# A new order of the engines' steps in a fused conditional MoE, linear attention and FFN kernel

## Chip, cores and metric

The kernel runs on one core of a Trainium2 chip. The metric is the device time of one execution in microseconds, taken on the chip; the median of several runs is compared.

## What is computed

The input x has 2 x 512 tokens of width 128 (N = 1024, D = 128), and `cond_8` is 2 x 8. Cut to what matters:

```python
# 1. conditional MoE on x: per batch the two best of 8 experts by cond_8, plus a shared expert
def mlp(x, g, u, d): return (gelu_tanh(x @ g) * (x @ u)) @ d          # 128 -> 512 -> 128
m = mlp(x, shared) + sum(w[b, e] * mlp(x, skill[e]) for e in top2(softmax(cond_8[b])))

# 2. an encoder layer with linear attention on m, 16 heads of 64, 64 features
q, k, v = m @ Wq, m @ Wk, m @ Wv
qf = exp(q @ proj - |q|^2/2 - max over features) + eps
kf = exp(k @ proj - |k|^2/2 - max over everything) + eps
num = qf @ (kf.T @ v);  den = qf . sum(kf);  attn = (num / den) @ Wo
o1 = layernorm(m + attn)
x1 = x + layernorm(o1 + elu(o1 @ W1 + b1) @ W2 + b2)

# 3. on x1[0] a masked linear map c2 (weights mixed by cond_8), then 8 FFN experts
z = x1 @ (sum_g cond_8[0, g] * weight[g] * mask).T + bias
y = sum_e coef[token, e] * (gelu(z @ w1[e]) @ w2[e])                  # 128 -> 512 -> 128
return x1 + y + bias
```

## The kernel before

Activations lie transposed, features on partitions and 512 tokens of one batch along the free axis. Weights that need more than one pass are split into a high and a low part: ScalarE copies the weight as fp32r into the ring `wring` (step `w_split` on ScalarE, L603), and GpSimd (numbers 1 to 13) or VectorE (0 and 14 to 21) writes the rest beside it (L548, L956). A product then takes three matmuls, low by high, high by low, high by high (`mm3`, L712 to L714). fp32 matmuls (L753, L914 and others) run as two passes each in the trace.

**The order is a table.** Each engine but SyncE runs a loop over the steps that `ORDER` lists for it, and a name with a number means the same step on every engine: each does its share of it. So `c_in 7` is two `mm3` on TensorE, a GELU on ScalarE and a product on VectorE. Engines meet through semaphores alone; an engine whose step waits holds up all that stands behind it in its list. The core of the loop:

```python
for part in ORDER[engine].split(","):
    name, numbers = part.split()
    first, _, last = numbers.partition("-")
    for i in range(int(first), int(last or first) + 1):
        yield name, i
```

The steps, in the order of the data:

- `router`, `route`: the two best experts of each batch. SyncE reads their numbers (L481) and starts the chosen experts' transfers, and behind the first expert's those for the fold: projT twice, wvT, wo, wqT, wkT (L492 to L496).
- `x_split`: x in two parts.
- `c_in 0-23`: gate and up products of six passes of four blocks (shared expert for both batches, then four chosen ones), GELU, product. `c_out 0-23`: the down product (L753). `c_in i` on VectorE needs `c_out i-4` done, on TensorE `c_in i-2` through VectorE.
- `fold_vo 0-3`: Wv by Wo, head by head, 8 matmul passes each (L763); `fold_vo 0` waits for all six fold transfers. `fold_m 0-3`: Wk and Wq by proj (L773).

```python
if i == 0:
    pe.wait_ge(d_fold, 96)
```

- `y 0-1` and `y_tok 0-1`: the sum m, in two parts, and by tokens.
- `k_proj 0-7`, `q_proj 0-7`: per 128 tokens, 12 matmuls on TensorE for two halves; ScalarE squares (`sq`) and for q copies (`qf`); VectorE makes sums and maxima by head; GpSimd subtracts (L560 for k, two half tiles L575 for q). q's matmuls use three banks in turn and wait for ScalarE to have read them.
- `k_max 0-2`: the maximum over all of k: VectorE, TensorE (L809), VectorE, TensorE (L812), VectorE. `k_exp` (ScalarE) needs it. `k_sum 0-1` (GpSimd, L569): three adds, the sum of exp over a batch.
- `ks 0-1`: that sum over tokens (L829), then on VectorE as `ksB` (L1034). `g 0-1`: exp(k) by m (L822). `kvo 0-1`: by the folded weights (L838).
- `q_exp 0-7`: exp on ScalarE, then on GpSimd times `ksB` (L581); `q_den` on VectorE: the denominators, and qf divided by them; `q_tr` transposes the result (L718); `attn` (L857) and `attn_sum` end attention. `x_bias` (VectorE, L1017 and L1018) adds biases to x and is needed only by `ln_out 1` and 3.
- `ln_stat`, `ln_norm`, `ln_out` (0, 1 for batch 0, 2, 3 for batch 1): the layernorms; rsqrt on GpSimd (L597), four `tensor_scalar` on VectorE (L1090), transposes (L718), scaling (L1102, L1099). `w1`, `elu`, `w2`, `enc_sum`: the encoder's FFN.
- `c2 0`: the masked map (L884) and its split into two parts on VectorE (L1119, L1121). `f_in 0-31`, `f_out 0-31`: the 8 FFN experts, four blocks each (L712 to L714, L914, for the last expert L909); `f_in 0` waits for c2. `f_sum`, `f_coef`, `f_base`: the weighted sum.

Of the kernel before, what the change touches and what calls it, by code (L numbers as in the profile page):

```python
# [74 lines left out]

ORDER = {
    "tensor": """
        c_in 0-1, c_out 0, c_in 2-3, c_out 1, c_in 4-6, c_out 2-6, c_in 7-8, c_out 7, c_in 9-10, fold_vo 0, c_out 8,
        fold_vo 1-3, c_in 11, c_out 9-10, c_in 12-13, c_out 11-12, c_in 14-15, c_out 13-14, c_in 16-19, fold_m 0-1,
        c_out 15-17, c_in 20, c_out 18, c_in 21-22, c_out 19-20, c_in 23, y_tok 0, c_out 21-23, k_proj 0-3, fold_m 2-3,  # L80
        k_proj 4-7, k_max 0, y_tok 1, k_max 1, q_proj 0-3, ks 0, g 0, q_proj 4, q_tr 0, kvo 0, q_tr 1, attn 0-1, q_tr 2,
        q_proj 5, q_tr 3, attn 2, ks 1, attn 3, g 1, ln_norm 0, w1 0-3, w2 0-3, q_proj 6-7, ln_norm 1, q_tr 4, c2 0,
        f_in 0, kvo 1, f_in 1-2, f_out 0-1, f_in 3-4, f_out 2, f_in 5, f_out 3, f_in 6-7, f_out 4, q_tr 5, attn 4,
        q_tr 6, f_in 8, f_out 5, f_in 9, f_out 6-7, f_in 10-11, f_out 8-9, q_tr 7, f_in 12-13, attn 5-7, f_out 10-13,
        f_in 14-15, ln_norm 2, f_in 16-17, w1 4-5, f_in 18, f_out 14-15, f_in 19-20, f_out 16, f_in 21, w1 6-7,
        f_out 17-20, f_in 22, w2 4, f_out 21, f_in 23, w2 5-7, f_in 24-25, f_out 22-24, f_in 26-27, f_out 25,
        f_in 28-29, f_out 26-27, f_in 30-31, ln_norm 3, f_out 28-31""",
    "scalar": """
        router 0, c_in 0, w_split 0-1, c_in 1-3, w_split 2-3, c_in 4-10, fold_vo 0-2, w_split 4, c_in 11, w_split 5-7,
        c_in 12-18, fold_vo 3, c_in 19, fold_m 0, w_split 8-10, y 0, w_split 11, c_in 20, w_split 12, c_in 21, fold_m 1,  # L90
        c_in 22-23, w_split 13, k_proj 0-1, y 1, k_proj 2-3, fold_m 2-3, k_proj 4-6, exp_table 0, k_proj 7, k_exp 0-1,
        q_proj 0, k_exp 2-3, q_proj 1-3, q_exp 0, k_exp 4-7, q_exp 1-3, g 0, q_proj 4, q_tr 0, kvo 0, q_tr 1-2,
        q_proj 5, q_tr 3, q_exp 4, g 1, w1 0-2, elu 0-1, w1 3, elu 2-3, q_proj 6, w_split 14, q_proj 7, w_split 15-17,
        q_exp 5-6, f_in 0, q_tr 4, f_in 1, w_split 18, f_in 2, w_split 19-20, f_in 3-4, kvo 1, f_in 5-7, q_exp 7,
        q_tr 5, f_in 8-11, q_tr 6-7, f_in 12-16, w_split 21, w1 4, f_in 17-18, w1 5, f_in 19, elu 4, f_in 20-21, w1 6-7,
        elu 5-7, f_in 22-31""",
    "vector": """
        router 0, x_split 0, route 0, c_in 0, w_split 0, c_in 1-2, x_split 1, c_in 3-21, c2_acc 0-1, fold_m 0, c_in 22,
        c2_acc 2-4, c_in 23, moe_coef 0, fold_m 1, y_tok 0, c2_acc 5-6, k_proj 0-3, fold_m 2-3, k_proj 4-7, k_max 0-2,
        y_tok 1, c2_acc 7, q_proj 0-3, ks 0, q_den 0-3, x_bias 0, attn_sum 0, q_proj 4, attn_sum 1, q_proj 5, ks 1,  # L100
        attn_sum 2-3, ln_stat 0, q_den 4, ln_norm 0, ln_out 0, w1 0-2, elu 0-1, w1 3, elu 2-3, enc_sum 0, ln_stat 1,
        q_proj 6, ln_norm 1, w_split 14, ln_out 1, w_split 15-16, c2 0, f_base 0, q_proj 7, q_den 5, w_split 17,
        f_sum 0, q_den 6, w_split 18-19, q_den 7, attn_sum 4, f_sum 1, attn_sum 5-7, ln_stat 2, w_split 20, ln_norm 2,
        f_sum 2, ln_out 2, w1 4-5, f_sum 3, elu 4, w1 6, elu 5, w1 7, elu 6-7, w_split 21, f_sum 4, enc_sum 1,
        ln_stat 3, ln_norm 3, f_coef 0-1, f_sum 5, f_coef 2, ln_out 3, f_coef 3, f_sum 6-7""",
    "gpsimd": """
        w_split 1-3, c2_mask 0, w_split 4-12, y 0-1, k_proj 0-7, w_split 13, k_sum 0, q_proj 0-3, q_exp 0-3, k_sum 1,
        q_proj 4-5, q_exp 4, ln_stat 0, ln_tok 0, ln_stat 1, q_proj 6-7, q_exp 5-7, ln_stat 2, ln_tok 1, ln_stat 3""",
}


# [1071 lines left out]
```

## Time and profile before

| | us |
|---|---|
| median of three runs | 241.6 (240.5 to 242.62) |
| the profiled execution | 242.07 |
| its span, first to last instruction | 240.3 |
| TensorE busy | 225.9 |
| VectorE busy | 155.7 |
| ScalarE busy | 130.1 |
| GpSimd busy | 98.1 |

The profile is of one execution. PE is TensorE's matmuls, DVE VectorE, ACT ScalarE, POOL GpSimd, SP SyncE; L12 is line 12 of the kernel. A matmul's end is modelled and overlaps the next one's start, so the distance between starts tells the pace: 0.23 us for a matmul of 512 columns in one pass, 0.43 for each pass of an fp32 one. Idle time in square brackets stands with what ended it.

### The profile page before, as it was taken

The page shows a single profiled execution, that of the slowest core. Times are in us where ns is not written, and L with a number is a line of the kernel's source. Part 1 is how long each engine was busy: PE and PEld are TensorE (multiplying, and loading weights), DVE is VectorE, ACT ScalarE, POOL GpSimd, SP SyncE. Part 2 cuts the span into 40 slices and gives each one's busy share as a digit, 9 for nine tenths or more (in the row PEclk, how much of TensorE's full clock was granted, in tenths as well). Part 3 has the DMA queues.
Part 4 walks back from the last instruction along what each step waited for, and adds up shares of the span by engine and source line. Part 5 has one row for each costly group of instructions (what it writes and reads, how often), then busy time and mean ns, then how long its engine had stood idle before and what let it go on. Part 6 is the DMA issues. An engine that isn't in the chain of part 4 may idle for free.

```text
span 240.3 us, 3166 instructions
## 1 busy us (share of the span) xinstructions
PE 225.9 (94%) x1029; PEld 159.0 (66%) x1029; DVE 155.7 (65%) x314; ACT 130.1 (54%) x208; POOL 98.1 (41%) x74
## 2 busy tenths in 40 slices
...
GB/s 148 98 233 232 318 268 177 41 4 45 44 3 0 3 0 0 0 0 3 241 112 3 33 0 257 137 0 3 0 44 0 48 0 44 6 42 0 0 0 87
DMA packets 16960, 16.06 MB, mean 67 GB/s; under 512 B 1304, under 2 KB 13592, under 8 KB 16816
## 3 DMA queue, kind: packets, MB, share of 16 engines
...
q8 instruction: 8, 0.13, 0.2%
q14 instruction: 8, 0.07, 0.1%
...
## 4 chain that ended last, share of the span: by engine, by line
PE 71%; DVE 14%; POOL 8%; issue 4%; DMA 2%; ACT 1%; SPq 0%; POOLq 0%; ACTq 0%
PE bank L712 11%; PE bank L714 11%; PE bank L713 11%; PE bank L914 10%; PE bank L753 9%; POOL qf L575 3%; PE bank L878 3%; PE bank L857 3%; PE bank L822 3%; PE bank L870 3%; PE bank L718 2%; DVE dpair L1045 2%; POOL kfs L569 2%; DMA lg<-in_cond 2%; PE bank L763 2%
## 5 line engine op out<-in xcount | busy, mean ns | idle before, releaser
L712 PE MATMUL bank<-xy,wring 128*128 128x512 f32 x76 | 40.1, 527 | 1.7 <-issue 1.7
L603 ACT ACTIVATE qf<-bank 128x512 f32<-128x512 f32 x40 | 23.9, 598 | 30.0 <-PE bank L714 27.1
L603 ACT ACTIVATE hs<-bank 128x512 f32<-128x512 f32 x32 | 19.0, 597 | 27.1 <-PE bank L714 24.3
L714 PE MATMUL bank<-xy,wring 128*128 128x512 f32 x76 | 30.1, 396 | 0.0
L713 PE MATMUL bank<-xy,wring 128*128 128x512 f32 x76 | 30.1, 395 | 0.0
L548 POOL TENSOR_TENSOR wring<-fbuf,wring 128x512 fp32r<-128x512 f32 x13 | 16.8, 1317 | 28.8 <-ACT wring L603 28.8
L965 DVE SCALAR_TENSOR_TENSOR hs<-bank,rt_w,qf 128x512 f32<-128x512 f32 x16 | 12.0, 750 | 25.6 <-PE bank L714 22.3
L712 PE MATMUL bank<-wring,xy 128*128 128x512 f32 x64 | 26.4, 412 | 1.9 <-ACT sq L603 1.2
L603 ACT ACTIVATE sq<-bank 128x512 f32<-128x512 f32 x32 | 19.1, 597 | 16.0 <-PE bank L714 14.0
L914 PE MATMUL bank<-hs,dring 128*128 128x512 f32 x56 | 26.5, 592 | 0.0
L714 PE MATMUL bank<-wring,xy 128*128 128x512 f32 x64 | 25.0, 391 | 0.0
L713 PE MATMUL bank<-wring,xy 128*128 128x512 f32 x64 | 25.0, 390 | 0.0
L597 POOL TENSOR_TENSOR rstd<-veps,nhalf 128x4 f32<-128x4 f32 x4 | 4.5, 1113 | 45.9 <-DVE veps L1081 45.9
L753 PE MATMUL bank<-hs,dring 128*128 128x512 f32 x48 | 22.7, 595 | 0.3 <-DVE hs L965 0.3
L581 POOL TENSOR_TENSOR prod<-qf,ksB 128x1024 f32<-128x1024 f32 x8 | 19.2, 2425 | 7.3 <-ACT qf L603 7.1
L712 PEld LDWEIGHTS bank<-xy,wring 128*128 128x128 f32 x76 | 14.3, 188 | 11.0 <-issue 8.2
L575 POOL TENSOR_TENSOR qf<-qf,qmd 128x512 f32<-128x512 f32 x16 | 16.5, 1049 | 12.0 <-DVE qmd L1028 12.0
L713 PEld LDWEIGHTS bank<-xy,wring 128*128 128x128 f32 x76 | 14.4, 189 | 7.4 <-issue 5.5
L560 POOL TENSOR_TENSOR kf<-kf,kdiag 128x1024 f32<-128x1024 f32 x8 | 15.1, 1910 | 4.0 <-DVE kdiag L1002 4.0
L714 PEld LDWEIGHTS bank<-xy,wring 128*128 128x128 f32 x76 | 14.4, 189 | 3.3
L712 PEld LDWEIGHTS bank<-wring,xy 128*128 128x128 f32 x64 | 12.0, 188 | 5.7 <-ACT sq L603 1.8
L857 PEld LDWEIGHTS bank<-kvo,fbuf 128*128 128x128 f32 x128 | 14.8, 192 | 1.2 <-issue 1.1
...
## 6 DMA issues: line engine op xcount, KB each, us to landing
...
kf<-in_wvT SPq DMA_DIRECT2D x1, 512.0 KB, 6.1
```

Source lines behind the costliest of these rows:

```text
L548: g.tensor_tensor(block(key, 1), arrival(i)[0], block(key, 0).bitcast(F32), ALU.subtract).then_inc(s_w, 1)
L560: g.tensor_tensor(heads(kf[:, i, :]), heads(kf[:, i, :]), per_head(kdiag[:, i, :], H), ALU.subtract).then_inc(s_karg, 1)
L575: g.tensor_tensor(q, q, per_head(qmd[:, i, u * HH:(u + 1) * HH], HH), ALU.subtract).then_inc(s_qarg, 1)
L581: g.tensor_tensor(prod[:, i % 2, :], qf[:, i % 4, :], ksB[:, :], ALU.mult).then_inc(s_prod, 1)
L603: return nc.scalar.activation(out, in_, f, **k)
L712: mm(out, lhs(1), rhs(0), start=start, stop=False)
L713: mm(out, lhs(0), rhs(1), start=False, stop=False)
L714: return mm(out, lhs(0), rhs(0), start=False, stop=stop)
L753: mm(ybank[b][:, :], down[:, i % C * P:(i % C + 1) * P], hs[:, i % HBUF, :], start=(k is None and i % C == 0), stop=(i + 1 == last_down[b] ...
L857: ins = mm(bank[6 + i % 2][:, 0:P], qT[:, a, j * P:(j + 1) * P], kvo[:, a * P:(a + 1) * P], start=(a == 0), stop=(a == PAIRS - 1))
L914: mm(bank[2 + e % 2][:, :], w2e[:, c * P:(c + 1) * P], hs[:, i % HBUF, :], start=(c == 0), stop=(c == C - 1)).then_inc(s_y2, 1)
L965: v.scalar_tensor_tensor(out=hs[:, i % HBUF, :], in0=up[i % 2][:, :], scalar=1.0 if k is None else rt_w[:, b, k:k + 1], in1=gl[:, i % 2, : ...
```

## The change

Only the table `ORDER` is new. Each list holds the same steps as before, in another order; operations, operands, buffers and waits stay. SyncE has no list, and its order stays. The table's rows are shown by what they do, apart from the two beginnings below; all line numbers after the table grow by three.

```diff
     "tensor": """
-        c_in 0-1, c_out 0, c_in 2-3, c_out 1, c_in 4-6, c_out 2-6, c_in 7-8, c_out 7, c_in 9-10, fold_vo 0, c_out 8,
+        c_in 0-1, c_out 0-1, c_in 2-3, c_out 2, c_in 4-6, c_out 3-6, fold_vo 0, c_in 7, fold_vo 1, c_in 8, c_out 7,
...
     "gpsimd": """
-        w_split 1-3, c2_mask 0, w_split 4-12, y 0-1, k_proj 0-7, w_split 13, k_sum 0, q_proj 0-3, q_exp 0-3, k_sum 1,
-        q_proj 4-5, q_exp 4, ln_stat 0, ln_tok 0, ln_stat 1, q_proj 6-7, q_exp 5-7, ln_stat 2, ln_tok 1, ln_stat 3""",
+        w_split 1-5, c2_mask 0, w_split 6-12, y 0-1, w_split 13, k_proj 0-7, k_sum 0, q_proj 0-2, q_exp 0, q_proj 3,
+        q_exp 1-3, k_sum 1, q_proj 4-5, q_exp 4, ln_stat 0, ln_tok 0, ln_stat 1, q_proj 6, q_exp 5-6, q_proj 7, q_exp 7,
+        ln_stat 2, ln_tok 1, ln_stat 3""",
```

Other moves that matter, each on all engines that share the step unless one is named. `fold_m 2-3` go ahead of `k_proj`, which then runs through; on TensorE `q_proj 0` goes ahead of `k_max 0`. On TensorE `kvo 0` and `q_tr 0` go ahead of `q_proj 4`, and `attn 0` and 1 stand apart with `q_tr 2` between them. On VectorE `x_bias` goes from behind `q_den 3` to behind `ln_stat 0`; `q_den 4` goes from ahead of `ln_norm 0` to behind `f_base`, beside `q_den 5`; `w_split 14` goes ahead of `enc_sum 0`, and `w_split 15` and 16 go from ahead of `c2` to behind it. On ScalarE `q_exp 5` goes from behind `q_proj 7` to ahead of it, and `elu 4-7` stand together. On TensorE `q_tr 4` goes from ahead of `c2 0` to behind `f_in 5`, and `ln_norm 3` from ahead of `f_out 28` to ahead of `f_in 29`.

**TensorE, about the fold.** L712 to L714 (before) and L715 to L717 (after) are `c_in`, L753 and L756 `c_out`, L763 and L766 `fold_vo`. Before:

```order
L712 MATMUL bank<-xy,wring 128x512 [waits s_w]
L713 MATMUL bank<-xy,wring 128x512
L714 MATMUL bank<-xy,wring 128x512
L763 MATMUL bank<-kf 128x128 [waits d_fold]
L763 MATMUL bank<-kf 128x128 x3
L753 MATMUL bank<-hs,dring 128x512 [waits s_h,d_dn1]
L763 MATMUL bank<-kf 128x128 x4
L763 MATMUL bank<-kf 128x128 [waits s_voev]
```

After:

```order
L756 MATMUL bank<-hs,dring 128x512 [waits s_h,d_dn0] x4
L766 MATMUL bank<-kf 128x128 [waits d_fold]
L766 MATMUL bank<-kf 128x128 x3
L715 MATMUL bank<-xy,wring 128x512 [waits s_h,s_wv]
L716 MATMUL bank<-xy,wring 128x512
L717 MATMUL bank<-xy,wring 128x512
L715 MATMUL bank<-xy,wring 128x512 [waits s_w]
L716 MATMUL bank<-xy,wring 128x512
L717 MATMUL bank<-xy,wring 128x512
L766 MATMUL bank<-kf 128x128 x4
```

The first `fold_vo` with its wait for `d_fold` stood behind `c_in 10` and now follows `c_out 6`; four `c_in` and a `c_out` that were ahead of it are now behind it.

**TensorE, about the maximum over keys.** L809 to L812 (after: L812 to L815) are `k_max`, L718 (L721) `y_tok 1`, the `wring,xy` rows `k_proj` and `q_proj`. Before:

```order
L714 MATMUL bank<-wring,xy 128x512
L809 MATMUL bank<-ident,kmx 1x128 [waits s_yk,s_m,s_kmx1]
L718 MATMUL bank<-ident,yT 128x128 [waits s_m,s_yh]
L718 MATMUL bank<-ident,yT 128x128 x3
L812 MATMUL bank<-kmx,minus 128x1 [waits s_kmx]
L712 MATMUL bank<-wring,xy 128x512 [waits s_m,s_sq,s_w,s_y]
```

After:

```order
L717 MATMUL bank<-wring,xy 128x512
L715 MATMUL bank<-wring,xy 128x512 [waits s_sq,s_m,s_w]
L716 MATMUL bank<-wring,xy 128x512
L717 MATMUL bank<-wring,xy 128x512
L715 MATMUL bank<-wring,xy 128x512 [waits s_sq]
L716 MATMUL bank<-wring,xy 128x512
L717 MATMUL bank<-wring,xy 128x512
L812 MATMUL bank<-ident,kmx 1x128 [waits s_yk,s_m,s_kmx1]
L721 MATMUL bank<-ident,yT 128x128 [waits s_m,s_yh]
L721 MATMUL bank<-ident,yT 128x128 x3
L815 MATMUL bank<-kmx,minus 128x1 [waits s_kmx]
L715 MATMUL bank<-wring,xy 128x512 [waits s_qc]
```

All of `q_proj 0`, which stood behind `k_max 1`, now stands ahead of `k_max 0` (its second half is seen here); what follows `k_max 1` is `q_proj 1`.

**GpSimd, about ln_norm 1.** L597 (L600) is `ln_stat`, L586, L591 and L594 (L589, L594 and L597) `ln_tok`, L575 (L578) `q_proj`, L581 (L584) `q_exp`. Before:

```order
L597 TENSOR_TENSOR rstd<-veps,nhalf 128x4 [waits s_ve]
L586 TENSOR_TENSOR kfs<-kfs 128x128 [waits d_rows]
L591 TENSOR_TENSOR kfs<-tbuf,kfs 128x512 [waits s_n]
L594 TENSOR_TENSOR kfs<-kfs 128x512 [waits s_ok,s_lnr]
L597 TENSOR_TENSOR rstd<-veps,nhalf 128x4 [waits s_ve]
L575 TENSOR_TENSOR qf<-qf,qmd 128x512 [waits s_qmd] x4
L581 TENSOR_TENSOR prod<-qf,ksB 128x1024 [waits s_den,s_ksev,s_qexp] x3
L597 TENSOR_TENSOR rstd<-veps,nhalf 128x4 [waits s_ve]
```

After:

```order
L600 TENSOR_TENSOR rstd<-veps,nhalf 128x4 [waits s_ve]
L589 TENSOR_TENSOR kfs<-kfs 128x128 [waits d_rows]
L594 TENSOR_TENSOR kfs<-tbuf,kfs 128x512 [waits s_n]
L597 TENSOR_TENSOR kfs<-kfs 128x512 [waits s_ok,s_lnr]
L600 TENSOR_TENSOR rstd<-veps,nhalf 128x4 [waits s_ve]
L578 TENSOR_TENSOR qf<-qf,qmd 128x512 [waits s_qmd] x2
L584 TENSOR_TENSOR prod<-qf,ksB 128x1024 [waits s_den,s_ksev,s_qexp] x2
L578 TENSOR_TENSOR qf<-qf,qmd 128x512 [waits s_qmd] x2
L584 TENSOR_TENSOR prod<-qf,ksB 128x1024 [waits s_den,s_ksev,s_qexp]
L600 TENSOR_TENSOR rstd<-veps,nhalf 128x4 [waits s_ve]
```

`q_exp 5` and 6 stood behind all four half tiles of `q_proj 6` and 7 and now stand between the two.

## Rows read from the trace of the kernel before

**Rows 1.** Windows: stretch, length, busy of PE, PEld, DVE, ACT, POOL; granted clock, DMA.

```profile
10.00:90.00 80.00, 80.00 (x341) 58.59 (x340) 43.83 (x85) 36.52 (x65) 31.33 (x22) 1.00 0.39 105
90.50:137.10 46.60, 41.98 (x232) 31.05 (x231) 38.73 (x77) 32.80 (x50) 39.91 (x25) 1.00 0.13 49
137.10:166.00 28.90, 23.54 (x99) 14.67 (x100) 23.85 (x53) 15.97 (x25) 9.52 (x8) 1.00 0.25 84
170.00:237.00 67.00, 66.88 (x306) 46.46 (x303) 40.89 (x76) 37.87 (x58) 12.69 (x8) 1.00 0.07 20
```

**Rows 2.** TensorE's timeline, 88 to 101: start, duration, instruction, [idle before, what ended it].

```profile
90.28 0.39 PE L714 MATMUL bank<-wring,xy 128*128 128x512 f32 x1
92.13 0.27 PE L809 MATMUL bank<-ident,kmx 128*1 128x128 f32 x1 [1.47 <-DVE kmx L1007]
...
95.48 0.50 PE L712 MATMUL bank<-wring,xy 128*128 128x512 f32 x1 [0.72 <-POOL wring L548]
...
100.41 0.50 PE L712 MATMUL bank<-wring,xy 128*128 128x512 f32 x1 [1.18 <-ACT sq L603]
```

**Rows 3.** TensorE's timeline at g 1.

```profile
137.19 7.10 PE L822 MATMUL bank<-kf,yk 128*128 128x512 f32 x16 [0.40 <-DVE ksB L1034]
```

**Rows 4.** TensorE's timeline from ln_norm 1 to f_in 0.

```profile
161.54 0.66 PE L718 MATMUL bank<-ident,tbuf 128*128 128x128 f32 x4 [1.39 <-DVE tbuf L1090]
162.04 1.04 PE L718 MATMUL bank<-ident,qf 128*128 128x128 f32 x8
...
165.84 0.61 PE L712 MATMUL bank<-xy,wring 128*128 128x512 f32 x1 [1.68 <-issue]
```

**Rows 5.** GpSimd's timeline in attention.

```profile
95.73 2.42 POOL L569 TENSOR_TENSOR kfs<-kf 128x1024 f32<-128x1024 f32 x1 [0.30 <-ACT kf L603]
...
103.79 8.06 POOL L575 TENSOR_TENSOR qf<-qf,qmd 128x512 f32<-128x512 f32 x8
111.80 9.40 POOL L581 TENSOR_TENSOR prod<-qf,ksB 128x1024 f32<-128x1024 f32 x4
```

**Rows 6.** SyncE's timeline, the issue of wkT.

```profile
15.91 2.59 SPq L496 DMA_DIRECT2D kf<-in_wkT  x1
```

**Rows 7.** DMA issues: count, size of one, median us from issue to landing.

```profile
kf<-in_wkT SPq DMA_DIRECT2D x1, 512.0 KB, 9.8
```

**Rows 8.** TensorE's timeline, c_out 2 to 6, c_in 8, fold_vo 0.

```profile
17.91 4.45 PE L753 MATMUL bank<-hs,dring 128*128 128x512 f32 x10
...
23.59 0.39 PE L712 MATMUL bank<-xy,wring 128*128 128x512 f32 x1
...
24.97 1.02 PE L753 MATMUL bank<-hs,dring 128*128 128x512 f32 x2
...
28.68 1.16 PE L763 MATMUL bank<-kf 64*128 64x128 f32 x8
```

**Rows 9.** Windows, 166 to 170.

```profile
166.00:168.00 2.00, 2.00 (x11) 1.25 (x12) 1.97 (x5) 0.66 (x2) 0.39 (x1) 0.50 0.03 8
168.00:170.00 2.00, 2.00 (x28) 2.00 (x24) 0.88 (x3) 0.92 (x2) 1.66 (x3) 0.64 0.00 0
```

**Rows 10.** VectorE's timeline, x_bias's second half and ln_norm 0.

```profile
126.24 2.60 DVE L1018 TENSOR_SCALAR xT<-xT,vec 128x512 f32<-128x512 f32 x1
...
143.04 1.11 DVE L1090 TENSOR_SCALAR tbuf<-tbuf,mv,rstd 128x128 f32<-128x128 f32 x4
```

**Rows 11.** GpSimd's timeline, a half tile of q_proj 6, q_exp 5 to 7.

```profile
159.78 1.11 POOL L575 TENSOR_TENSOR qf<-qf,qmd 128x512 f32<-128x512 f32 x1 [0.34 <-DVE qmd L1028]
...
170.00 4.72 POOL L581 TENSOR_TENSOR prod<-qf,ksB 128x1024 f32<-128x1024 f32 x2
181.82 2.72 POOL L581 TENSOR_TENSOR prod<-qf,ksB 128x1024 f32<-128x1024 f32 x1 [7.10 <-ACT qf L603]
```

**Rows 12.** VectorE's timeline, ln_norm 1 and w_split 18 and 19.

```profile
159.65 1.84 DVE L1090 TENSOR_SCALAR tbuf<-tbuf,mv,rstd 128x128 f32<-128x128 f32 x4
...
181.63 3.47 DVE L956 TENSOR_TENSOR wring<-kf,wring 128x512 fp32r<-128x512 f32 x2
```

More of the change, by code:

```diff
@@ L77 @@
     "tensor": """
-        c_in 0-1, c_out 0, c_in 2-3, c_out 1, c_in 4-6, c_out 2-6, c_in 7-8, c_out 7, c_in 9-10, fold_vo 0, c_out 8,
[L79 to L87, printed above, removed]
@@ L88 @@
-    "scalar": """
[L89 to L96, printed above, removed]
@@ L97 @@
-    "vector": """
[L98 to L105, printed above, removed]
+        c_in 0-1, c_out 0-1, c_in 2-3, c_out 2, c_in 4-6, c_out 3-6, fold_vo 0, c_in 7, fold_vo 1, c_in 8, c_out 7,
@@ new lines @@
+        fold_vo 2-3, c_in 9, c_out 8, c_in 10-12, c_out 9, fold_m 0-1, c_out 10-11, c_in 13-14, c_out 12-13, c_in 15-16,
+        c_out 14-16, c_in 17-20, y_tok 0, c_in 21, c_out 17, c_in 22-23, fold_m 2, c_out 18-19, fold_m 3, c_out 20-23,
+        k_proj 0-7, q_proj 0, k_max 0, y_tok 1, k_max 1, q_proj 1-3, ks 0, g 0, kvo 0, q_tr 0, q_proj 4, q_tr 1, attn 0,
+        q_tr 2, attn 1, q_proj 5, q_tr 3, attn 2, ks 1, attn 3, g 1, ln_norm 0, w1 0-3, w2 0-3, q_proj 6-7, ln_norm 1,
+        c2 0, f_in 0, kvo 1, f_in 1, f_out 0, f_in 2, f_out 1, f_in 3-4, f_out 2, f_in 5, q_tr 4, f_in 6-7, q_tr 5,
```

24 lines of the change are left out of this document (added).

## Prediction

> **What bounds the kernel now.** I read the windows first. From 10 to 90 us TensorE is busy throughout, and from 170 to 237 for 66.9 of 67; its idle time lies between, 4.6 us from k_proj to g 1 and 5.4 from g 1 to f_in 0 [rows 1]. In the full stretches steps may change places for nothing, but a wait put before any step costs its full length. The timeline then shows what ended the idle time. After k_proj, which issues its last matmul at 90.28 and is through with it at 90.5, TensorE waits until 92.13 for the maximum over keys, 0.72 for a low part of wq from GpSimd (95.48), and 1.18 for ScalarE's squares (100.41) [rows 2]. The rest is small pieces, until g 1 begins at 137.19, released by VectorE's ks 1 [rows 3]. The second idle stretch ends with the chain ln_norm 1, ln_out 1, c2, f_in 0: 1.39 and 1.68 of waiting [rows 4]. GpSimd is busy for 39.9 of the 46.6 us from k_proj to g 1 [rows 1] and without a break from 103.79 past 121 [rows 5], so attention is set by the chain k_exp, k_sum, q_proj, q_exp, q_den as much as by TensorE.
>
> **Part 1, the fold of wv and wo put forward.** fold_vo 0 waits for 96 counts of d_fold, that is six transfers; the last is wkT. SyncE issues it at 15.91 and it lands 9.8 later, at 25.7 [rows 6, 7]. SyncE's order is not changed, and it starts these transfers behind the router, whose place is kept too, so they land at 25.7 again. Before, fold_vo 0 stood behind c_in 10, at 28.68, and found them landed. Now it stands behind c_out 6. Before, c_out 2 to 6 ran from 17.91 as ten passes of 0.43 and ended at 22.2 [rows 8]; the start may gain a few tenths, as c_out 1 now fills a short wait ahead of c_in 2, and I take 0.2. So TensorE stands from 22.0 to 25.75, 3.75 us, with c_in 7 and all later steps queued behind fold_vo 0, and with ScalarE, VectorE and GpSimd waiting for those. Up to 90 TensorE was full, so nothing there takes the wait in: k_proj ends 3.5 later. One c_in step (1.38, from 23.59 to 24.97 [rows 8]) less or more ahead of the wait gives the bounds, 2.1 and 4.9; I take 3.5.
>
> **Part 2, the clock after that wait.** Before, the granted clock fell once: after the two waits of 1.39 and 1.68, with some 3 us of work between them, it stood at half (1.2 of 2.4 GHz) from 166 for 2 us and for 1.4 of the next two [rows 4, 9]. The wait of 1.47 at 92.13 brought no fall [rows 1, 2]. A pause of 3.75 in one piece is longer than any of these, so I expect a fall. A low stretch of 3.4 us loses 1.7 if TensorE works throughout it, and less if part of it lies in the wait: 0 to 1.7, and I take 1.2. The Trainium skill ("TensorE: Matmul & The Clock Gate", "HAM oscillation — how this bites in real kernels") says that waits for data in which TensorE idles set its clock back, and that each such wait pays for it anew; the fall at 166 agrees, and by the rule the sum would hold the full 1.7 here.
>
> **Part 3, from k_proj to g 1.** Times are from k_proj's end. k_max 0 now stands behind q_proj 0 (twelve matmuls of 0.23, 2.7 us), which hides the wait for the maximum; w_split 13 is made ahead of k_proj, which takes the 0.72 away. But the maximum itself comes later: k_max 0 at +2.7 instead of +1.6. GpSimd's k_sum, which began 3.6 after k_max 0 (92.13, 95.73), begins at +6.3 instead of +5.2 and, with 8.1 as before, ends at +14.4 [rows 2, 5]. Only six half tiles of q_proj (1.0 each) stand ahead of q_exp 0, not eight; with its 2.35 it ends at +22.7 instead of +23.7. q_proj 3 (2.0), now behind it, holds q_exp 1 to 3 up, so VectorE's q_den 3 ends at +36.0; before, it was done ahead of x_bias's second half, at 126.24 or +35.7 [rows 10]. Then x_bias is gone from VectorE's way to ks 1; its second half took 2.60 and both some 3.0 [rows 10]. From x_bias's second half to g 1 there were 11.0 us, of which 2.6 go: +44.4. TensorE by its own steps (k_exp 0 to 3 still stop two q_proj steps, for 1.2 and 1.4; kvo 0, no longer covered by q_proj 4, waits 0.9 for G) comes to g 1 at +44.6. Before, it was 137.19 less 90.5, +46.7 [rows 3]. Gain 2.1; bounds 0.5 (if the 1.1 that GpSimd starts later and the half us of q_den both reach g 1) and 4.6 (all of TensorE's idle time there [rows 1]). x_bias lands in front of ln_norm 0, where g 1's 7.1 on TensorE cover it [rows 3]; uncovered it would cost up to 2.6. On ScalarE the ELU steps are gathered, where it has room: nothing.
>
> **Part 4, q_exp 5 beside ln_norm 1.** GpSimd now runs q_exp 5 right behind q_proj 6; before, it came behind q_proj 7, at 170.00 [rows 11]. ScalarE's q_exp 5 is moved forward with it, so its input is ready. ln_norm 1 is four instructions on VectorE. They took 1.84 and not 1.11 as in ln_norm 0, because the second sat out GpSimd's half tile of q_proj 6 at 159.78 [rows 10 to 12]. When that half tile ends, the second instruction gets through; q_exp 5 has been waiting since and comes ahead of the third. The trace has this pattern: two w_split on VectorE at 181.63 took 3.47, because q_exp 7 got in between them at 181.82 and ran 2.72 [rows 11, 12]. q_exp takes 2.36 (170.00: two in 4.72), so ln_norm 1 ends 2.4 later, and ln_out 1, c2 and f_in 0 follow it one by one. Bounds 0 and 2.5; I take 2.4. The Trainium skill ("SBUF — State Buffer", "Who interferes with whom") calls this an exclusive lock: a GpSimd instruction and a VectorE instruction in a two-port mode, or with two inputs in SBUF, shut each other out for a whole instruction, and the one that comes first wins. The stretched instructions agree; by the rule the sum is the same where q_exp 5 comes first and 2.4 less where ln_norm 1's third instruction does.
>
> **Part 5, from c2 on.** q_tr 4 (eight transposes from 162.04, 0.87 of TensorE) filled the wait for ln_out 1 and cost nothing [rows 4]. It now stands behind f_in 5, where TensorE is full, and costs its 0.87; leaving it out ahead of c2 saves nothing, since c2 waits for ln_out 1 anyway. w_split 14 to 16, taken out of VectorE's way to c2, lay beside ln_norm 1's transposes and c2's matmul: nothing. If ScalarE's q_tr 4 and 5 hold up two gelus of f_in, it is 1.5; if q_tr 4 finds a gap, 0. I take 0.9.
>
> **Sum.** The profiled execution took 242.07, its span 240.3 and 1.8 around it. +3.5 +1.2 -2.1 +2.4 +0.9 = +5.9 makes 248.0 on that execution; the median of the runs is 241.6, 0.5 below it, so 247.5. A measurement of this kernel tells about 1% from no change, so faster is below 239.2 and slower above 244.0.
>
> **Rivals.** (a) ln_norm 1's third instruction gets ahead of q_exp 5: 247.5 less 2.4 is 245.1, and 243.9 if the clock holds as well. For it, the two requests come within tenths of a us of each other; against it, the pair at 181.63. (b) Attention gives all its idle time back, because k_exp no longer stops q_proj: a gain of 4.6 from k_proj to g 1, with neither the clock nor the port paid, gives 241.6 +3.5 -4.6 +0.9 = 241.4, not slower; it decides from a gain of 4.4. Against it, GpSimd's 39.9 of 46.6. (c) There is no wait at fold_vo 0, since the transfers land by 22: 247.5 less 3.5 and 1.2 is 242.8, and 240.4 without the port's 2.4. It needs landings 3.7 earlier than the trace's. (d) The clock falls a second time or for longer ahead of f_in 0, where the wait is longer now and q_tr 4 no longer lies in it: another 1.7 to 2.5, 249.2 to 250. By the rule of the Trainium skill named in part 2 this is what happens.
>
> **Chances and range.** The forecast 0.48 (its own range 245.5 to 249), (a) 0.28, (b) 0.05, (c) 0.06, (d) 0.13. The range's low end takes in (a) with a steady clock, the high end (d): 243.4 to 250. Faster 0.03, the best of (b) and (c); within 1% 0.16, the rest of these and (a) with a steady clock; slower 0.81.
>
> **What would show it.** Right: TensorE has one gap of 3 to 4 us from about 22, ended by wkT's DMA, with the granted clock at half in it or right behind it; k_proj ends near 95; g 1 begins 44 to 45 after that; ln_norm 1's four instructions take about 4 us, with q_exp 5 ahead of the third; f_in 0 begins near 171. Wrong: fold_vo 0 without a gap (part 1, and with it the sign), g 1 as far behind k_proj as before (part 3), or ln_norm 1 in 1.8 (part 4).

## The result, and the profile after

The changed kernel takes 252.0 us (median of 6 executions, 249.2 to 253.2) against 240.9 for the kernel before on the same chip: ratio 1.0404, 95% interval 1.0363 to 1.0446, slower. The forecast was 247.5, its range 243.4 to 250.0. The profiled execution took 252.5, with a span of 250.7 and a mean granted clock of 0.96 (before: 242.07, 240.3, 0.99). Executions of the changed kernel differ by how long TensorE stays at the lower clock, 0.959 to 0.972 in the mean, which moves the time by some 3 us; so the terms below are taken from stretches of single profiled executions, the verdicts from medians.

TensorE's waits from 22 to 26 us, after (engine, line, released by; us in total, times, longest):

```profile
PE bank L766 <- DMA kf<-in_wkT: 3.4, 1, 3.4
```

TensorE's timeline behind it (start, duration, instruction, idle before):

```profile
21.68 0.59 PE L756 MATMUL bank<-hs,dring 128*128 128x512 f32 x1
25.69 2.00 PE L766 MATMUL bank<-kf 64*128 64x128 f32 x8 [3.42 <-DMA kf<-in_wkT]
27.62 0.79 PE L715 MATMUL bank<-xy,wring 128*128 128x512 f32 x1
28.21 0.63 PE L716 MATMUL bank<-xy,wring 128*128 128x512 f32 x1
...
35.20 1.44 PE L756 MATMUL bank<-hs,dring 128*128 128x512 f32 x2
...
98.83 0.39 PE L715 MATMUL bank<-wring,xy 128*128 128x512 f32 x1
```

The wait of part 1 is there. But fold_vo 0 (L766) takes 2.00 us where it took 1.16, and a matmul of c_in 0.63 where it took 0.39 [rows 8]. The windows say why, and for how long (length, busy of PE, PEld, DVE, ACT, POOL, granted clock, DMA share, GB/s):

```profile
22.00:25.80 3.80, 0.38 (x2) 0.11 (x2) 0.00 (x0) 0.00 (x0) 0.00 (x0) 1.00 1.14 247
25.80:36.00 10.20, 10.20 (x29) 7.67 (x30) 3.02 (x4) 3.03 (x6) 0.15 (x1) 0.50 0.88 286
...
98.80:143.50 44.70, 41.66 (x232) 30.69 (x231) 37.45 (x75) 33.30 (x50) 38.97 (x25) 1.00 0.13 50
...
166.00:169.20 3.20, 0.97 (x3) 0.48 (x3) 3.20 (x3) 3.10 (x6) 3.14 (x2) 0.99 0.00 0
169.20:179.40 10.20, 7.34 (x33) 4.66 (x35) 6.71 (x14) 2.81 (x4) 0.00 (x0) 0.50 0.01 2
179.40:247.00 67.60, 67.60 (x318) 47.46 (x315) 42.15 (x81) 35.66 (x57) 13.02 (x8) 1.00 0.07 20
```

Behind the wait TensorE ran 10.2 us at 1.2 GHz, busy the whole time; behind the next long wait, ahead of ln_norm 1, again 10.2 us. Before there was one such low stretch, 3.4 us long (166.0 to 169.4; [rows 9] show most of it). K_proj's end (98.83, where q_proj 0 now follows directly) is 8.3 us later than before.

The attention, and the way from ln_norm 1 to f_in 0, on TensorE:

```profile
143.51 7.03 PE L825 MATMUL bank<-kf,yk 128*128 128x512 f32 x16
...
169.53 1.12 PE L721 MATMUL bank<-ident,tbuf 128*128 128x128 f32 x4 [2.56 <-DVE tbuf L1093]
171.50 2.08 PE L887 MATMUL bank<-yT,c2b 128*128 128x512 f32 x2 [0.85 <-DVE yT L1102]
175.25 0.77 PE L715 MATMUL bank<-xy,wring 128*128 128x512 f32 x1 [1.68 <-issue]
```

G 1 begins 44.7 us behind k_proj's end; it was 46.7 [rows 3]. The wait ahead of ln_norm 1 is 2.56 where it was 1.39, and from ln_norm 1 to f_in 0 it takes 5.7 where it took 4.3 [rows 4]. VectorE's ln_norm 1 and GpSimd beside it:

```profile
165.58 3.90 DVE L1093 TENSOR_SCALAR tbuf<-tbuf,mv,rstd 128x128 f32<-128x128 f32 x4
...
165.71 1.11 POOL L578 TENSOR_TENSOR qf<-qf,qmd 128x512 f32<-128x512 f32 x1 [0.34 <-DVE qmd L1031]
166.79 2.35 POOL L584 TENSOR_TENSOR prod<-qf,ksB 128x1024 f32<-128x1024 f32 x1
```

The four instructions take 3.90, not 1.84 [rows 12]: the second sits out q_proj 6's half tile, the third q_exp 5.

In stretches of TensorE's timeline, the 10.4 us between the two spans are as follows (from start to start; k_proj ends 0.23 behind the start of its last matmul):

| Stretch | before | after | difference |
|---|---|---|---|
| first instruction to c_out 6 | 21.34 | 21.25 | -0.1 |
| c_out 6 to k_proj's end | 69.17 | 77.58 | +8.4 |
| k_proj's end to g 1 | 46.7 | 44.7 | -2.0 |
| g 1 to ln_norm 1 | 24.35 | 26.02 | +1.7 |
| ln_norm 1 to the last product (f_out 31) | 74.91 | 77.31 | +2.4 |

### The profile page after: what moved, and what is told of

The parts are those of the page before. It is cut to its first block, busy times and chain, and to the rows that moved or that the text cites. A ratio compares the mean times of both kernels' runs of the same rounds, so it can differ in the third digit from the quotient of the medians.

```text
span 250.7 us, 3164 instructions
## 1 busy us (share of the span) xinstructions
PE 231.9 (92%) x1029; PEld 163.0 (65%) x1029; DVE 156.1 (62%) x314; ACT 127.4 (51%) x206; POOL 99.0 (39%) x74
## 4 chain that ended last, share of the span: by engine, by line
PE 72%; DVE 7%; POOL 6%; DMA 6%; SPq 3%; issue 3%; ACT 1%; ACTq 0%; POOLq 0%
PE bank L715 11%; PE bank L717 10%; PE bank L716 10%; PE bank L917 10%; PE bank L756 6%; PE bank L860 6%; DMA kf<-in_wkT 4%; PE bank L721 4%; PE bank L881 3%; PE bank L825 3%; POOL qf L578 3%; PE bank L766 2%; PE bank L873 2%; POOL kfs L572 2%; POOL prod L584 2%
## 5 line engine op out<-in xcount | busy, mean ns | idle before, releaser
L715 PE MATMUL bank<-xy,wring 128*128 128x512 f32 x76 | 40.4, 531 | 1.7 <-issue 1.7
L717 PE MATMUL bank<-xy,wring 128*128 128x512 f32 x76 | 31.1, 409 | 0.0
L716 PE MATMUL bank<-xy,wring 128*128 128x512 f32 x76 | 30.9, 407 | 0.0
L715 PE MATMUL bank<-wring,xy 128*128 128x512 f32 x64 | 26.1, 408 | 2.5 <-ACT sq L606 2.5
L584 POOL TENSOR_TENSOR prod<-qf,ksB 128x1024 f32<-128x1024 f32 x8 | 18.9, 2377 | 20.6 <-DVE dpair L1048 11.7
L917 PE MATMUL bank<-hs,dring 128*128 128x512 f32 x56 | 26.8, 592 | 0.0
L717 PE MATMUL bank<-wring,xy 128*128 128x512 f32 x64 | 25.0, 391 | 0.0
L756 PE MATMUL bank<-hs,dring 128*128 128x512 f32 x48 | 23.0, 602 | 0.4 <-DVE hs L968 0.4
L600 POOL TENSOR_TENSOR rstd<-veps,nhalf 128x4 f32<-128x4 f32 x4 | 4.6, 1153 | 44.9 <-DVE veps L1084 44.9
L715 PEld LDWEIGHTS bank<-xy,wring 128*128 128x128 f32 x76 | 14.9, 196 | 11.3 <-issue 9.3
L716 PEld LDWEIGHTS bank<-xy,wring 128*128 128x128 f32 x76 | 15.1, 198 | 6.5 <-issue 4.5
L578 POOL TENSOR_TENSOR qf<-qf,qmd 128x512 f32<-128x512 f32 x16 | 17.5, 1111 | 1.4 <-DVE qmd L1031 1.4
L717 PEld LDWEIGHTS bank<-xy,wring 128*128 128x128 f32 x76 | 15.0, 197 | 3.5
L715 PEld LDWEIGHTS bank<-wring,xy 128*128 128x128 f32 x64 | 12.0, 188 | 6.3 <-ACT sq L606 3.8
```

The costliest lines, as they stand in the source:

```text
L578: g.tensor_tensor(q, q, per_head(qmd[:, i, u * HH:(u + 1) * HH], HH), ALU.subtract).then_inc(s_qarg, 1)
L584: g.tensor_tensor(prod[:, i % 2, :], qf[:, i % 4, :], ksB[:, :], ALU.mult).then_inc(s_prod, 1)
L715: mm(out, lhs(1), rhs(0), start=start, stop=False)
L716: mm(out, lhs(0), rhs(1), start=False, stop=False)
L717: return mm(out, lhs(0), rhs(0), start=False, stop=stop)
L756: mm(ybank[b][:, :], down[:, i % C * P:(i % C + 1) * P], hs[:, i % HBUF, :], start=(k is None and i % C == 0), stop=(i + 1 == last_down[b] ...
```

## The experiments

Theory: the wait at fold_vo 0 costs its own length and, through the clock, more than predicted; the rest is the lock-out of ln_norm 1, that is, its VectorE instructions sitting out GpSimd's, and a second low stretch behind it. Rivals: the loss belongs to fold_vo 0's place and not to its wait; the low clock does not come from TensorE's idleness; or the loss comes from the attention. "Changed" and "before" stand for the two kernels.

### The first stage

**1. Fold put back** (changed; ScalarE's copies of the fold go back with it):

```diff
-c_out 3-6, fold_vo 0, c_in 7, fold_vo 1, c_in 8, c_out 7, fold_vo 2-3, c_in 9, c_out 8, c_in 10-12
+c_out 3-6, c_in 7-8, c_out 7, c_in 9-10, fold_vo 0, c_out 8, fold_vo 1-3, c_in 11-12
```

> The changed kernel with the four fold_vo steps put back behind c_in 10, as they stood before, on TensorE and ScalarE; all else of the change stays. Theory A (the forward fold_vo 0 stops TensorE for 3.5 us on wkT's load, and TensorE then works at half clock for some 10 us, which costs 4.8 more): no stop near 22, no low stretch from 25.8, k_proj ends near 90.5 instead of 98.8, and the time falls by about 8.3 us, to 243.5 or so (242.5 to 244.5). Rival B (the wait costs its 3.5 us, and the clock falls there in any case, since the load and router stages leave gaps of their own): the time falls by 3.5 us only, to 248.5. Rival C (the lost time sits in the attention and behind it and only shows early): the time falls by less than 2 us.

Measured 250.4 us, ratio 1.038 (1.035 to 1.042): 1.6 less than the changed kernel, not 8. A different wait stands in the place of the first. TensorE, then VectorE, in this run:

```profile
24.76 0.39 PE L717 MATMUL bank<-xy,wring 128*128 128x512 f32 x1
29.22 2.05 PE L756 MATMUL bank<-hs,dring 128*128 128x512 f32 x2 [4.07 <-DVE hs L968]
```

```profile
26.49 1.27 DVE L978 SCALAR_TENSOR_TENSOR rbuf<-rbuf,eid 8x1024 f32<-8x1024 int32 x1 [6.72 <-DMA rbuf<-in_moe_w]
27.79 0.68 DVE L980 TENSOR_TENSOR rbuf<-rbuf 8x512 f32<-8x512 f32 x1
28.40 0.67 DVE L968 SCALAR_TENSOR_TENSOR hs<-bank,qf 128x512 f32<-128x512 f32 x1
```

The change also put VectorE's moe_coef 0 (L978, L980) from behind c_in 23 to ahead of c_in 7, a move that neither the list of moves nor the prediction names, and it waits for the load of moe_w. In the changed kernel that wait lies beside TensorE's; here it holds back c_in 7's product hs, and with it c_out 7 (L756), by 4.1 us, and from 28.1, inside this wait, the clock stood at half for 6.8 us.

**2. The semaphore split** (changed; wqT and wkT count on a new semaphore, for which fold_m 0 waits):

```diff
-pe.wait_ge(d_fold, 96)
+pe.wait_ge(d_fold, 64)
```

> The changed kernel in its own order, with one semaphore made two: fold_vo 0 waits for the loads that the fold_vo steps read (projT, wvT, wo), and the loads of wqT and wkT have a semaphore of their own, for which fold_m 0 waits. Theory A (the wait for wkT and what it does to the clock are the whole loss of the first stage): fold_vo 0 begins right behind c_out 6, near 22.3, without a stop over 0.5 us, the clock stays full, k_proj ends near 90.5, and the time is about 243.5 us (242.5 to 244.5). Rival B (the place of fold_vo 0, not the load, is what costs: its work there holds up c_in 7 and 8 by itself): no stop, but still some microseconds over the variant with fold_vo put back, 245 or more.

Measured 245.4, ratio 1.018 (1.015 to 1.021). There is no wait at fold_vo 0 (L767) and no low clock in the first stage. TensorE's timeline:

```profile
22.17 1.16 PE L767 MATMUL bank<-kf 64*128 64x128 f32 x8
...
29.20 1.10 PE L757 MATMUL bank<-hs,dring 128*128 128x512 f32 x2 [1.61 <-DVE hs L971]
```

K_proj ends at 92.5: 6.3 us earlier than in the changed kernel, 2 us later than before. The time is where rival B had it, but the only wait of TensorE from 20 to 75 us is that of 1.6 us at c_out 7 (L757), for moe_coef's product again. It is shorter than in run 1, since fold_vo 0 and 1 now give TensorE 2.2 us of work ahead of c_out 7. So the fold's place costs little; its wait for wkT does.

**3. One step moved in the kernel before** (fold_vo 0 ahead of c_in 7, TensorE only):

```diff
-c_out 2-6, c_in 7-8, c_out 7, c_in 9-10, fold_vo 0, c_out 8
+c_out 2-6, fold_vo 0, c_in 7-8, c_out 7, c_in 9-10, c_out 8
```

> The kernel before with one edit: fold_vo 0 alone put ahead of c_in 7 on TensorE. Theory A: the one moved step brings a stop of 3 to 3.6 us that wkT's load ends, and a low clock for about 10 us behind it, so k_proj ends some 8 us later than before, and the time goes up by 7.5 to 8.5 us, to 248.5 to 249.5. The clock term as predicted (1.2 us, bounds 0 to 1.7): up by 3.5 to 5.2 us, 244.5 to 246. Rival B (it takes several moved steps, or the order of the loads, to lose the clock): a stop of 3.5 us with the clock at full behind it, up by 3.5.

Measured 247.0, ratio 1.027 (1.023 to 1.032). In its profiled execution the wait is 2.9 us, the low stretch behind it 3.4 (27.3 to 30.7), and k_proj ends at 95.05, 4.5 late: the two predicted terms together (4.7) fit here, with a shorter wait and more for the clock than predicted (3.5 and 1.2). The median lies between the two forecasts, and the executions differ: two showed a mean clock of 0.986 (246.5 and 246.7 us), two 0.979 (247.4 and 248.6).

**4. and 5. TensorE kept at work in the wait** (changed; WAITING is 28, then 14):

```diff
+for n in range(WAITING):
+    mm(fbank[1][:, 0:P], ones[:, :], ones[:, :], start=True, stop=True)
 pe.wait_ge(d_fold, 96)
```

> The changed kernel with 28 added products of ones by ones (128 by 128) on TensorE between c_out 6 and fold_vo 0's wait; they go into the fold bank, and nobody reads them. The wait for wkT stays, so fold_vo 0 begins at the same time, near 25.7, and only what TensorE did in the 3.4 us before differs. Theory A (TensorE's idleness in the wait is what brings the low clock): the clock stays full behind 25.8, c_in 7 takes 1.4 us instead of 2.9, k_proj ends near 94 instead of 98.8, and the time falls by 4 to 5 us, to about 247.2. Rival C (the low clock there has another cause, the load of the chip for example): the stretch from 25.8 stays at half and the time is 252 as it was.

> The changed kernel with 14 added products of ones by ones ahead of fold_vo 0's wait instead of 28 (whose 6.2 us had made fold_vo 0 come 3 us later than the load). 14 take 3.1 us, so fold_vo 0 begins when the load lands, near 25.7, as in the changed kernel. Theory A (the clock's part of the first stop is some 4.6 us when the low stretch is 10.2 us long, and is given by TensorE's idleness in the wait alone): no low clock behind 25.7, 68.5 us from fold_vo 0 to k_proj's end instead of 73.1, k_proj ends at 94.2 to 94.4, and the time falls to 247.5 (246.5 to 248.5), which is the forecast on record. Rival B (the run with 28 was quicker because the products ran on past the load's landing, so that more data had arrived): the stretch stays low and the time stays at 250 to 252.

28 gave 250.8, but fold_vo 0 began at 28.65; 14 gave 248.2, ratio 1.027 (1.022 to 1.031), with fold_vo 0 at 25.95. TensorE's timeline and windows with 14:

```profile
22.51 3.29 PE L763 MATMUL bank<-ones 128*128 128x128 f32 x28
25.95 1.16 PE L769 MATMUL bank<-kf 64*128 64x128 f32 x8 [0.16 <-DMA kf<-in_wkT]
27.04 0.50 PE L716 MATMUL bank<-xy,wring 128*128 128x512 f32 x1
27.37 0.40 PE L717 MATMUL bank<-xy,wring 128*128 128x512 f32 x1
```

```profile
22.00:25.90 3.90, 3.79 (x30) 3.28 (x28) 0.00 (x0) 0.00 (x0) 0.00 (x0) 1.00 1.16 248
25.90:36.00 10.10, 10.05 (x53) 7.68 (x54) 3.51 (x5) 3.91 (x7) 3.61 (x3) 1.00 1.07 345
```

The wait is as long as it was, the clock stays at 2.4 GHz, and in the ten microseconds behind it TensorE issues 53 instructions instead of 29. That settles the cause of the first low stretch: TensorE's idleness in the wait. (Each of the added products shows as two records.)

**6. and 7. moe_coef put back**, alone and with the fold (changed):

```diff
-x_split 1, c_in 3-6, moe_coef 0, c_in 7-10
+x_split 1, c_in 3-10
...
-c_in 22-23, fold_m 3
+c_in 22-23, moe_coef 0, fold_m 3
```

> The changed kernel with moe_coef 0 alone put back behind c_in 23 on VectorE; fold_vo 0 stays early. Theory A (VectorE's wait for moe_w lies wholly beside TensorE's wait for wkT and the slow products behind it, so it costs nothing while that is there): 251 to 252.5 us, as the changed kernel, k_proj ending within 1 us of 98.8. Rival B (moe_coef is what keeps the clock low for 10 us instead of 3.4 behind fold_vo 0, since it also stops c_out 7): the low stretch from 25.8 is 3.4 us long, k_proj ends near 95, and the time falls by 3 to 4 us, to about 248.

> The changed kernel with fold_vo 0 to 3 back behind c_in 10, and VectorE's moe_coef 0 back behind c_in 23 as well. Theory A, as the first four runs leave it: the first stage has two stops, one inside the other. Behind TensorE's wait for wkT stands VectorE's moe_coef 0, put ahead of c_in 7, which waits to 26.2 us for the load of moe_w and holds up the product that c_out 7 reads; with fold_vo alone put back that stop takes over (4.1 us, and a low clock of 6.8 us behind it). With both put back neither stop nor low clock is left in the first stage: k_proj ends at 90.5 to 91.5 instead of 98.8, and the time is 243 to 244.5 us (before's, less 2.0 between k_proj and g 1, more 4.1 from g 1 to the end). Rival B (the later stop has another source in the new order, the weights' splitting for example): about 250, as with fold_vo alone put back.

Alone: 252.1, no difference, low stretch 10.2 as in the changed kernel. With the fold: 245.8, ratio 1.015 (1.009 to 1.021); no wait of the first stage for a load and no low clock, k_proj's end at 91.97. The 1.5 us that are left are mostly of my making: 0.9 is fold_vo 2 waiting for ScalarE's copy of fold_vo 0, in the place that I gave this copy, and 0.3 a later start. Where the steps stand, the two waits cover each other: at k_proj's end the fold put back brings 1.4 us, moe_coef put back nothing, both together 6.9. Run 2, which takes away the wait for wkT alone and leaves the fold's work ahead of c_out 7, brings 6.3.

From fold_vo 0 to k_proj's end five profiled executions ran the same steps, and the last row's differs there only by moe_coef 0. Their low stretches have four lengths (timelines; the price is against the first row):

| Run | fold_vo 0 to k_proj's end | low clock behind fold_vo 0's wait | price |
|---|---|---|---|
| 14 added products | 68.47 | 0 | |
| 28 added products | 68.49 | 0 | 0.0 |
| q_tr 4 put back (below) | 69.99 | 3.4 | 1.5 |
| q_exp 5 put back (below) | 71.13 | 6.8 | 2.7 |
| changed | 73.14 | 10.2 | 4.7 |
| moe_coef put back | 73.22 | 10.2 | 4.8 |

The edits of the third and fourth row lie 70 us and more behind this stretch, so they did not shorten it; what decides the length of a low stretch was not found.

### From ln_norm 1 on

**8. q_exp 5 and 6 put back** (changed, GpSimd):

```diff
-q_proj 6, q_exp 5-6, q_proj 7, q_exp 7
+q_proj 6-7, q_exp 5-7
```

> The changed kernel with GpSimd's q_exp 5 and 6 put back behind q_proj 7. Theory A (q_exp 5 gets between ln_norm 1's second and third instructions on the shared port and keeps VectorE out until it ends): ln_norm 1 on VectorE takes 1.8 us instead of 3.9, TensorE's ln_norm 1 comes about 2 us earlier against ln_norm 0, and the time falls by 1.7 to 3.1 us (the upper end where the low clock behind the wait gets shorter with it), to 249 to 250.3. Rival B (VectorE gets the same hold-up from q_proj 7, which then runs there): no change beyond 0.5 us.

Measured 244.5, ratio 1.013 (1.004 to 1.022). VectorE's ln_norm 1, and TensorE's clock from there on:

```profile
163.56 1.84 DVE L1093 TENSOR_SCALAR tbuf<-tbuf,mv,rstd 128x128 f32<-128x128 f32 x4
```

```profile
164.90:172.50 7.60, 4.55 (x42) 2.93 (x41) 5.56 (x11) 4.98 (x7) 0.76 (x1) 1.00 0.01 2
172.50:239.00 66.50, 66.50 (x306) 46.70 (x305) 42.98 (x84) 35.64 (x57) 14.25 (x9) 1.00 0.07 20
```

From TensorE's ln_norm 0 to ln_norm 1 it is 17.09 instead of 19.15: the lock-out costs 2.1. From ln_norm 1 to the last product it is 73.91 instead of 77.31: the 10.2 us of low clock cost 3.4. (The two joined orders below whose profiles have no low clock there take 73.9 too.) The profiled execution is 7.5 us shorter, more than these 5.5 and more than expected; the other 2.0 are the first low stretch, 6.8 us long here.

**9. q_tr 4 put back** (changed; TensorE, with q_den 4 ahead of ln_norm 0 and x_bias behind it on VectorE):

```diff
-q_proj 6-7, ln_norm 1, c2 0, f_in 0
+q_proj 6-7, ln_norm 1, q_tr 4, c2 0, f_in 0
```

> The changed kernel with q_tr 4 put back ahead of c2 0 on TensorE (on ScalarE behind f_in 0), and, since q_tr 4 reads what q_den 4 leaves, q_den 4 ahead of ln_norm 0 on VectorE, with x_bias 0 behind ln_norm 0. Theory A (q_tr 4 fills a wait ahead of c2 0 and costs its 1 us behind f_in 5): from f_in 0 to the end 71.6 us instead of 72.6, ln_norm 1 to f_in 0 no longer, the time falls by 0.9 us, to 251. Rival B (without q_tr 4 TensorE stands idle there, and that is what makes the second low stretch 10.2 us long instead of 3.4): the stretch is 3.4 us again, and the time falls by 2 to 3 us, to 249.5. Rival C (the later x_bias or earlier q_den costs it back): no change.

Measured 250.3, ratio 1.033 (1.029 to 1.038). This shows the lock-out with one more instruction. With q_den 4 done early GpSimd may run q_exp 6 right behind q_exp 5, and VectorE's ln_norm 1, then GpSimd, show:

```profile
163.54 5.94 DVE L1093 TENSOR_SCALAR tbuf<-tbuf,mv,rstd 128x128 f32<-128x128 f32 x4
```

```profile
163.67 1.11 POOL L578 TENSOR_TENSOR qf<-qf,qmd 128x512 f32<-128x512 f32 x1 [0.35 <-DVE qmd L1031]
164.75 4.64 POOL L584 TENSOR_TENSOR prod<-qf,ksB 128x1024 f32<-128x1024 f32 x2
```

VectorE's four instructions take 1.84, 3.90 and 5.94 us with one, two and three of GpSimd's beside them: each of these is sat out by one of the four. From f_in 0 to the last product, at full clock, it is 69.09 against 69.60 in run 8: an estimate of 0.5 for q_tr 4's later place, as q_exp 5 and 6 and q_den 4 stand in other places too.

**10. The lock-out put into the kernel before** (GpSimd as below; q_exp 5 ahead of q_proj 7 on ScalarE):

```diff
-q_proj 6-7, q_exp 5-7
+q_proj 6, q_exp 5-6, q_proj 7, q_exp 7
```

> The kernel before with q_exp 5 and 6 put ahead of q_proj 7 on GpSimd and q_exp 5 ahead of q_proj 7 on ScalarE, as in the changed kernel, and nothing else. Theory A (q_exp 5 gets in between ln_norm 1's second and third instructions, and the longer wait of TensorE brings a longer low clock): ln_norm 1 on VectorE takes 3.9 us instead of 1.8, TensorE's ln_norm 1 comes 2 us later against ln_norm 0, the low stretch there is longer than 3.4 us, and the time rises by 2 to 5.5 us (243.5 to 247). The term as predicted (the hold-up alone, 2.4): up by 2 to 2.4 us, the low stretch still 3.4. Rival B (it takes the moved q_tr 4 as well, since q_tr 4 here still stands in the wait ahead of c2 0): less than 1 us.

Measured 245.3, ratio 1.015 (1.010 to 1.020). Ln_norm 1 takes 3.91 on VectorE and comes 2.1 later on TensorE (19.42 behind ln_norm 0, before 17.34). The low stretch is not longer, but there are two, 3.4 each (163.4 and 170.3), and from ln_norm 1 to the last product it is 76.32, 1.4 more: both terms, from a single reordering, with q_tr 4 still in its old place.

**11. TensorE kept at work ahead of ln_norm 1** (run 7's kernel, with both put back):

```diff
+for n in range((0, 10, 0, 0)[i]):
+    mm(bank[6][:, 0:P], ones[:, :], ones[:, :], start=True, stop=True)
 pe.wait_ge(s_n, i + 1)
```

> The kernel with fold_vo and moe_coef put back (245.8 us), with ten added products of ones by ones on TensorE ahead of ln_norm 1's wait; they go into the bank that ln_norm 1 then writes, and nobody reads them. q_exp 5 still gets between ln_norm 1's instructions on VectorE, so ln_norm 1's transposes come as late as they did; only what TensorE did in the 2.6 us before differs. Theory A (the 10.2 us of low clock behind that wait come from TensorE's idleness in it, and cost 3.5 of the 5.4 us that the undone q_exp 5 gave back): the low stretch goes or shrinks, g 1 to the end falls from 104.4 to about 101, the time to 242.3. Rival B (the low clock there comes from the gap between c2 0 and f_in 0, or from the attention's many short stops ahead of it): the stretch stays and the time stays within 1 us of 245.8.

Measured 242.7, ratio 1.006 (1.003 to 1.009), 3.0 less than without them (2.3 when each is taken against the kernel before on its own chip), near the 242.3 expected from the wait alone; seven of ten executions show a mean clock of 1.00, where run 7's second kernel showed 0.98 at most. Not all kept it: the profiled one, the longest with 245.6, has two low stretches of 3.4 us, one from 35.5 behind a wait of 1.1 at fold_vo 2, one from 168.6 at f_in 0.

### Putting the parts together

**12. to 14. The joined order:** before's lists up to k_proj 7, then the changed kernel's with q_exp 5 and 6 put back; then with w_split 13 moved on GpSimd; then with six added products ahead of ln_norm 1's wait, as in run 11.

```diff
-y 0-1, k_proj 0-7, w_split 13, k_sum 0
+y 0-1, w_split 13, k_proj 0-7, k_sum 0
```

> The order of the kernel before up to k_proj 7 (k_sum 0 on GpSimd) on all four engines, and from there the changed kernel's, but with q_exp 5 and 6 behind q_proj 7 on GpSimd. Theory A (the change's only gain is the 2 us between k_proj and g 1, its losses are the two stops of the first stage and q_exp 5 at the port, each with a low clock behind it, and the parts add up): the first stage as before (k_proj ends near 90.5), 44.5 us to g 1, 98.9 us from g 1 to the last product as in the run with q_exp 5 put back, no low stretch but the last: 238.6 us, 3.5 below before's median on the same chip (ratio 0.985). Rival B (part of what the later stages gained in that run was work that the long first stage had let the other engines finish early): 240 to 242, no difference from before.

> The joined order (the kernel before's up to k_proj 7, then the changed kernel's with q_exp 5 and 6 put back) with one step moved: GpSimd's w_split 13 ahead of k_proj 0, as in the changed kernel, where the joined order had it behind k_proj 7. There q_proj 0, which the changed kernel's order puts right behind k_proj 7 on TensorE, waited 3.3 us for that step, with a low clock of 3.4 us behind it. Theory A (that wait is all that was lost at the join, and the parts add up): q_proj 0 without a stop, g 1 44.5 us after k_proj's end near 90.5, 98.9 us from g 1 to the last product, 238.6 us (237.5 to 240). Rival B (w_split 13 ahead of k_proj 0 holds up k_proj on GpSimd, and the wait comes back there): k_proj ends later by 1 to 2 us, and the time is 240 to 242.

> The joined order with w_split 13 ahead of k_proj, and six added products of ones by ones on TensorE ahead of ln_norm 1's wait, into the bank that ln_norm 1 then writes; nobody reads them. Without them four of twelve executions ran at full clock and took 238.7 us, the others had up to 10 us of low clock from about 160 and took up to 242.5. Theory A (that stretch too comes from TensorE's idleness ahead of ln_norm 1): the low executions go, the median is 238.8 (238.5 to 239.5), ratio to before 0.99. Rival B (the stretch comes from the shorter stops inside q_proj 7 or from the wait ahead of f_in 0): executions of 240 to 242.5 stay, median near 240.3.

The first gave 245.9, ratio 1.018 (1.012 to 1.024), a miss: q_proj 0, now right behind k_proj 7, waited for GpSimd's w_split 13 (the last row), which before's order had there:

```profile
92.45 1.90 POOL L562 TENSOR_TENSOR kf<-kf,kdiag 128x1024 f32<-128x1024 f32 x1 [0.81 <-DVE kdiag L1004]
94.30 1.26 POOL L550 TENSOR_TENSOR wring<-fbuf,wring 128x512 fp32r<-128x512 f32 x1
```

With w_split 13 moved: 240.3, ratio 0.994 (0.990 to 0.998), the only order here with a median below that of the kernel before, by 0.6%, too little to call it faster. Five of its twelve executions ran at full clock; four of them took 238.7, the sum of the parts as expected (238.6), the fifth 240.3. The profiled one took 242.5, with 10.2 us of low clock from 160.3, though ln_norm 1 takes its 1.84 there and q_exp 5 does not get in. With the added products the mean clock was 0.993 or more in all twelve executions, but the time was 241.1, ratio 0.998 (0.995 to 1.000), no gain: they ran past VectorE's end (ln_norm 1 17.75 behind ln_norm 0 instead of 17.09), and executions at full clock still differ by up to 1.8 us (239.4 to 241.1), which stays unexplained.

## Why the prediction was wrong, point by point

The wait, the attention's gain, the lock-out and the cost of q_tr 4 came as told, near their sizes; the step that failed is part 2, the clock term: "A low stretch of 3.4 us loses 1.7 if TensorE works throughout it", taken as 1.2 with bounds 0 to 1.7. That price is right (1.5 for 3.4 us in the table above). Wrong was to take the length of the one low stretch in the trace for the length of any: behind a wait of 3.4 us in one piece it was up to 10.2 us, and the price 4.7, outside the bounds. A second term, rival (d), stood outside the sum and came.

- Part 1, the wait: predicted 3.5. Measured without its low clock (14 added products), c_out 6 to k_proj's end takes 72.77 against 69.17 before: 3.6.
- Part 2: 77.58 less 72.77, 4.8, instead of 1.2. By the Trainium skill ("TensorE: Matmul & The Clock Gate", "HAM oscillation — how this bites in real kernels") a wait for data costs TensorE its clock; the 14 added products agree, since the clock held when the wait was filled. Its worked example has 1.67 us at the lower clock for each wait; here it was 3.4 to 10.2 us, and the measurement decides.
- Part 3, the attention: predicted -2.1, measured -2.0, and 44.6 to 44.7 us from k_proj's end to g 1 in every run with the new order there that has no wait at q_proj 0. The steps on the way came too: GpSimd's k_sum begins at +6.3 and ends at +14.4, q_exp 0 ends at +22.7, all three as predicted.
- Part 4, the lock-out: predicted 2.4, measured 2.1 by undoing it and 2.1 by putting it into the kernel before. That q_exp 5 gets in ahead of the third instruction was right: the third starts at 166.83 and takes 2.39 us beside q_exp 5, so rival (a) did not occur. The traces agree with the rule of the Trainium skill named there ("SBUF — State Buffer", "Who interferes with whom"): VectorE's run grows by about one GpSimd instruction at a time (1.84, 3.90, 5.94 us).
- Part 5, q_tr 4: predicted 0.9, estimated from two runs at 0.5.
- Rival (d), a longer fall ahead of f_in 0, came on top of the forecast: 3.4 for the second low stretch, of which before's 3.4 us of low clock already paid some 1.5 (74.91 less 73.91, and 0.5 for q_tr 4), so +1.9, an estimate; predicted 1.7 to 2.5, with a chance of 0.13. What brings it is shown in part: filling the wait ahead of ln_norm 1 left seven of ten executions without low clock, but the joined order had 10.2 us there in one execution without the lock-out.
- Rival (c) priced the kernel without fold_vo 0's wait at 242.8. That wait taken away by itself (run 2) gave 245.4: moe_coef 0's wait, which the prediction does not name, holds TensorE up for 1.6 us next, and the second low stretch stays. With the fold's steps put back as well (run 1) it is 4.1 and a low clock of its own, 250.4.

The sum on the spans, in us: -0.1 + 3.6 + 4.8 - 2.0 + 1.7 (the lock-out, less 0.4 gained beside it) + 1.9 + 0.5 = 10.4. Of the 4.5 us by which the profiled execution missed 248.0, 3.6 are the first low stretch and 1.9 the second; smaller terms go the other way.
